# First-hop conversions as an addition of a PSUM zero, and norms with broadcast operands in PSUM, in a two-layer graph network

**Profile.** How to read it: one execution, slowest core, us unless ns; L and a number is a source line. 1 busy time by engine, 2 the same in 40 slices (tenths; PEclk the granted TensorE clock), 3 DMA queues, 4 the chain that set the end, 5 groups by cost and what they waited for, 6 DMA issues and landing times.

```text
span 9937.9 us, 125640 instructions
## 1 busy us (share of the span) xinstructions
PE 5524.2 (56%) x39252; PEld 4364.7 (44%) x39253; DVE 4060.4 (41%) x9268; ACT 2703.4 (27%) x3084; POOL 6327.4 (64%) x6293
## 2 busy tenths in 40 slices
PE   4566655555555666666500000039407687769999
PEld 2444443434434444444300000039307575559998
DVE  3655544444444655555540000014203355535555
ACT  1222222222222222222100000026204342246766
POOL 2777777777777777777787777778777777000000
PEclk9756555555555566655555555569758787779999
DMA  5777411111111111111111000026204342246655
GB/s 169 255 247 248 158 36 35 36 35 35 36 35 35 36 35 34 36 35 34 41 39 42 0 0 0 0 64 174 73 0 132 106 119 70 86 124 183 191 183 168
DMA packets 658793, 836.21 MB, mean 84 GB/s; under 512 B 295468, under 2 KB 521160, under 8 KB 657872
## 3 DMA queue, kind: packets, MB, share of 16 engines
q1 hardware_dynamic: 430816, 721.24, 23.2%
q0 software_dynamic: 200800, 103.24, 5.8%
q10 hardware_dynamic: 27018, 9.90, 0.4%
HBM read 604.47 MB, written 229.32 MB: 84 GB/s over the span
## 4 chain that ended last, share of the span: by engine, by line
POOL 58%; issue 19%; PE 16%; DVE 3%; SPq 2%; DMA 1%; ACT 0%; DVEq 0%; POOLq 0%; ACTq 0%
POOL arena L761 29%; POOL counts L775 29%; PE bank L1088 8%; PE compared L1088 4%; PE sums L1088 2%; DVE added L1451 2%; SPq L656 1%; SPq L657 1%; DMA digits<-H 1%; DVE arena L1446 1%; PE bank L979 0%; PE bank L990 0%; SPq L555 0%; PE bank L987 0%; DVE H L1451 0%
## 5 line engine op out<-in xcount | busy, mean ns | idle before, releaser
L775 POOL DMA_INDIRECT counts<-weight,cell x3125 | 3293.7, 1054 | 953.5 <-issue 953.5
L761 POOL DMA_INDIRECT arena<-node_rows,idx x3125 | 2998.0, 959 | 1090.6 <-issue 952.2
L891 ACT ACTIVATE arena<-arena 128x1792 bf16<-128x1792 uint8 x864 | 1462.8, 1696 | 2957.6 <-DMA arena<-counts 2314.3
L1088 PE MATMUL compared<-arena 128*128 (+1 forms) x6944 | 1191.0, 255 | 1932.0 <-DVE arena L1446 1891.5
L1446 DVE CAST arena<-arena 128x1792 bf16<-128x1792 uint8 x854 | 934.0, 1100 | 2829.9 <-DMA arena<-counts 2278.0
L1088 PE MATMUL bank<-arena 128*128 (+1 forms) x13888 | 1523.5, 256 | 0.0
L1088 PEld LDWEIGHTS compared<-arena 128*128 128x128 bf16 x6944 | 647.5, 101 | 1964.7 <-issue 1870.6
L1088 PEld LDWEIGHTS bank<-arena 128*128 128x128 bf16 x13888 | 1253.2, 102 | 10.7
L857 ACT ACTIVATE H<-bank 128x512 bf16<-128x512 f32 x500 | 253.3, 507 | 3339.6 <-DVE bank L1356 3339.4
L1356 DVE TENSOR_TENSOR bank<-bank,arena 128x512 f32<-128x512 f32 x500 | 293.6, 587 | 1800.0 <-DMA arena<-node_rows,idx 1459.9
L1044 PE MATMUL bank<-b2e,ones_b 3*128 3x512 bf16 x500 | 249.1, 498 | 1072.2 <-DVE H L1366 1072.2
(11 more groups left out here) (223 smaller groups left out, 4908.8 us busy)
## 6 DMA issues: line engine op xcount, KB each, us to landing
arena<-counts SPq DMA_DIRECT2D x1736, 224.0 KB
counts<-X SPq DMA_DIRECT2D x124, 1568.0 KB
arena<-in_edge_attr SPq DMA_DIRECT2D x125, 448.0 KB
arena<-node_rows,idx POOLq DMA_INDIRECT x3125, 2.5
counts<-weight,cell POOLq DMA_INDIRECT x3125
arena<-hop_parts SPq DMA_DIRECT2D x248, 48.0 KB, 1.8
hop_parts<-OH ACTq DMA_DIRECT2D x14, 672.0 KB, 4.4
digits<-H SPq DMA_DIRECT2D x12, 781.2 KB
```

Source lines behind the costliest of these rows:

```text
L761: e.indirect_dma_start(out=rows[:, q, k, :], out_offset=None, in_=node_rows, in_offset=bass.IndirectOffsetOnAxis(ap=idx[:, q, k:k + 1], ax ...
L775: e.indirect_dma_start(out=put_to, out_offset=bass.IndirectOffsetOnAxis(ap=cell[:, t:t + 1], axis=0), in_=weight[:, t:t + 1], in_offset=No ...
L891: nc.scalar.activation(ring[:, a, :, :], raw[:, a, :, :], ACT.Copy).then_inc(s_conv[a], 1)
L1088: mm = nc.tensor.matmul(o, ring[:, a, b, :], moving, start=False, stop=False)
```

**Starting point.**

- median of 3 runs: 9923.74 us (9919.83 to 9924.2)
- the profiled execution's own time: 9939.66 us
- its span, first to last instruction: 9937.9 us
- POOL busy: 6327.4 us (64%), 6293 instructions
- PE busy: 5524.2 us (56%)
- DVE busy: 4060.4 us (41%)
- ACT busy: 2703.4 us (27%)
- puts, line 775: 3125, 3293.7 us busy
- gathers, line 761: 3125, 2998.0 us busy
- DVE conversions, line 1446: 854, 934.0 us busy, 1100 ns each
- granted TensorE clock, mean: 0.664 of full speed

**Reference program.**

```
# layer 0: messages from a small network on nodes and edges
x_t = mlp(x);  e_t = mlp(edge_attr)
agg = segment_sum(x_t[src] * e_t * dp_scale, dst)
x1 = layernorm(x + layernorm(x + agg * res_w) * gamma + beta)

# layer 1: two hops over the graph with self loops
deg = in-degree by dst (plus 1);  w = deg**-0.5
h = x1
for _ in range(2):
    h = segment_sum(w[row] * w[col] * h[col], row)   # row = src, col = dst
out = layernorm(x1 + h @ W.T + b)
```

**Patch.** Two PSUM uses are added, both in `last_bank`, which is free at these times. In the norms, the mean, the reciprocal deviation, `dinv`, gamma and beta are held in PSUM, the large subtraction and products read their broadcast operand there, and the square is taken by ACT into `H`. In the first hop, DVE's conversions are no longer copies: they add a zero, read from a 128-column strip of PSUM, to the bytes. The strip is set to zero after all 62 pairs of rows are copied. The second hop's conversions stay as they are.

```
+        mean_p, std_p, dinv_p = (last_bank[:, n * B:(n + 1) * B] for n in range(3))
+        gam_p, bet_p = (last_bank[:, 3 * B + n * D:3 * B + (n + 1) * D] for n in range(2))
+        zero_p = last_bank[:, 512 - P:512]
...
-            def deviation(n):
+            def deviation(n, to):
                 e.wait_ge(s_var, n + 1)
-                nc.scalar.activation(std[:, :], var[:, :], ACT.Sqrt).then_inc(s_dev, 1)
-            for n in range(3):
-                deviation(n)
+                nc.scalar.activation(to, var[:, :], ACT.Sqrt).then_inc(s_dev, 1)
+            deviation(0, std[:, :])
+            for n, t in ((1, U), (2, X)):
+                e.wait_ge(s_centred, n)
+                nc.scalar.activation(H, t[:, :, :], ACT.Square).then_inc(s_square, 1)
+                deviation(n, std_p)
...
-            def norm(t, to, squares, n):
-                link(nc.vector.tensor_reduce(mean[:, :], t, AX.X, ALU.add))
-                link(nc.vector.tensor_scalar(mean[:, :], mean[:, :], 1.0 / D, None, ALU.mult))
-                link(nc.vector.tensor_tensor(t, t, spread(mean[:, :]), ALU.subtract))
-                link(nc.vector.tensor_tensor(squares, t, t, ALU.mult))
-                link(nc.vector.tensor_reduce(var[:, :], squares, AX.X, ALU.add))
+            def norm(t, to, n):
+                link(nc.vector.tensor_reduce(mean_p, t, AX.X, ALU.add))
+                link(nc.vector.tensor_scalar(mean_p, mean_p, 1.0 / D, None, ALU.mult))
+                nc.vector.tensor_tensor(to, t, spread(mean_p), ALU.subtract).then_inc(s_centred, 1)
+                e.wait_ge(s_square, n)
+                link(nc.vector.tensor_reduce(var[:, :], H, AX.X, ALU.add))
...
-                link(nc.vector.reciprocal(std[:, :], std[:, :]))
-                link(nc.vector.tensor_tensor(to, t, spread(std[:, :]), ALU.mult))
+                link(nc.vector.reciprocal(std_p, std_p))
+                link(nc.vector.tensor_tensor(to, to, spread(std_p), ALU.mult))
...
+            link(nc.vector.tensor_copy(gam_p, gam[:, :]))
+            link(nc.vector.tensor_copy(bet_p, bet[:, :]))
...
+            link(nc.vector.tensor_copy(dinv_p, dinv[:, :]))
+            norm(U[:, :, :], U[:, :, :], 1)
+            link(nc.vector.tensor_tensor(U[:, :, :], U[:, :, :], gam_p.unsqueeze(1).to_broadcast(wide), ALU.mult))
+            link(nc.vector.tensor_tensor(U[:, :, :], U[:, :, :], bet_p.unsqueeze(1).to_broadcast(wide), ALU.add))
             link(nc.vector.tensor_tensor(U[:, :, :], U[:, :, :], X[:, :, :], ALU.add))
+            norm(U[:, :, :], X[:, :, :], 2)
+            link(nc.vector.tensor_tensor(U[:, :, :], X[:, :, :], spread(dinv_p), ALU.mult))
...
-                        nc.vector.tensor_copy(ring[:, a, :, :], raw[:, a, :, :]).then_inc(s_conv[a], 1)
+                        if h == 0:
+                            i = nc.vector.tensor_tensor(ring[:, a, :, :], raw[:, a, :, :],
+                                                        zero_p.unsqueeze(1).to_broadcast([P, BG, P]), ALU.add)
+                        else:
+                            i = nc.vector.tensor_copy(ring[:, a, :, :], raw[:, a, :, :])
+                        i.then_inc(s_conv[a], 1)
...
+            e.wait_ge(s_rows_in, ROW_PAIRS)
+            link(nc.vector.memset(zero_p, 0.0))
```

More of the change, by code:

```diff
@@ L343, in gnn_two_layers @@
         s_var = sem("variance_made")
+        s_centred = sem("rows_centred")
+        s_square = sem("rows_squared")
         s_dev = sem("deviation_made")
@@ L1420, in _ @@
             link(nc.vector.tensor_tensor(dinv2[:, :], dinv[:, :], dinv[:, :], ALU.mult))
-            norm(U[:, :, :], U[:, :, :], H[:, :, :], 1)
-            link(nc.vector.tensor_tensor(U[:, :, :], U[:, :, :], gam[:, :].unsqueeze(1).to_broadcast(wide), ALU.mult))
-            link(nc.vector.tensor_tensor(U[:, :, :], U[:, :, :], bet[:, :].unsqueeze(1).to_broadcast(wide), ALU.add))
+            link(nc.vector.tensor_copy(dinv_p, dinv[:, :]))
+            norm(U[:, :, :], U[:, :, :], 1)
+            link(nc.vector.tensor_tensor(U[:, :, :], U[:, :, :], gam_p.unsqueeze(1).to_broadcast(wide), ALU.mult))
+            link(nc.vector.tensor_tensor(U[:, :, :], U[:, :, :], bet_p.unsqueeze(1).to_broadcast(wide), ALU.add))
             link(nc.vector.tensor_tensor(U[:, :, :], U[:, :, :], X[:, :, :], ALU.add))
-            norm(U[:, :, :], X[:, :, :], H[:, :, :], 2)
-            link(nc.vector.tensor_tensor(U[:, :, :], X[:, :, :], spread(dinv[:, :]), ALU.mult))
+            norm(U[:, :, :], X[:, :, :], 2)
+            link(nc.vector.tensor_tensor(U[:, :, :], X[:, :, :], spread(dinv_p), ALU.mult))
             def make_parts(h, ig):
```

**Estimate beforehand.** POOL, issuing indirect puts, was taken to bound the kernel up to the third segment's opening. Gains of 182 us there, less 39 + 3 + 3, gave -137 us: 9787 us against the median of 9923.74, range 9760 to 9840.

**Effect.** The kernel now needs 1.3% less time.

The changed kernel takes 9790.57 us (median of 3 runs, 9788.53 to 9791.1) against 9923.74: a ratio of 0.9866, with a 95% interval of 0.9844 to 0.9889, so 133 us or 1.3% less. The forecast was 9787, in a range of 9760 to 9840. The profiled execution took 9791.1 us, its span is 9789.3.

What follows compares the result with a forecast made beforehand.

Steps and rivals of the forecast that it cites:

- Norms, 51 us: In the norms, nine of 11 large two-operand DVE instructions stop holding up POOL's puts, 5.67 us each: 51 us gained.
- openings, near 7371 and 7723: First conversions of the second and third segments were expected near 7371 and 7723 in the changed kernel's trace.
- The first two segments' conversions, 78.9 and 51.8 us: Puts beside 168 and 112 conversions in segments one and two lose their whole excess: 78.9 and 51.8 us gained.
- Behind the third opening, 39 + 3 us: Segments three to eight lose 39 us by bare first conversions, plus 3 us by late slots in the third segment.
- 42 x 0.93: 42 groups in segments three to eight each wait 0.93 us longer for their bare first conversion: +39 us.
- The work of the first two segments: The second segment's work ends 3 us late, after the puts; the first's growth, under 60 us, is covered.
- the slip of 0.6 a round: In a group, each round of loads through the ring slots was to take 0.6 us longer than PE's 4.62.
- 2.02 + 3.2 = 5.2: Round time in us: a 2.02 conversion plus 3.2 until its slot returns, midway between readings of 3.52 and 2.80.
- (a): Rival: DVE's growth shows in every round, in the second segment and behind it; -89 us, 9835 us; 15%.
- (b): Rival: tensor_tensor stops POOL even with a PSUM operand, about 1.33 us per conversion, no norms gain; 10210 us; 4%.
- (c): Rival: only the norms' gain fails, as tensor_tensor would not stall descriptor writing; -86 us, 9838 us; 2%.
- (d): Rival: nothing slips and other waits catch up to half of the bare first conversions; 9762 to 9781 us; 9%.

Runs made afterwards that it cites:

- version 4: The changed kernel, but the zero is added only in the first two segments and the first hop casts from the third on; 9737.15 us, ratio 0.9811.
- version 5: The changed kernel, but the zero is added in the first segment only and segments two to eight are cast; 9793.3 us, ratio 0.9866.
- Version 2: The kernel before with only the norms changed; every conversion stays a cast and there is no strip of zeros; 9870.62 us, ratio 0.9946.
- Version 1: The kernel before with only the first hop's conversions changed to adding the zero from PSUM, norms as before; 9842.75 us, ratio 0.9915.
- version 3: The changed kernel with the added zero read from an SBUF tile instead of PSUM, nothing else different; 10130.25 us, ratio 1.0205.
- version 6: The changed kernel, but from the third segment on slot 0 of each group's first round is cast, all others add the zero; 9738.8 us, ratio 0.9811.

**Why the prediction was right, point by point.**

**What bounds.** The puts up to the third opening, and nothing of POOL after it: shown by versions 4 and 5. The same zero is worth 56 us in the second segment and loses 53 behind the opening.

**Norms, 51 us.** Version 2 gives 51. In the traces the first opening comes 66.6 us earlier, but 11.7 of these arise before the norms (the last gather begins at 4896.07, where it was 4907.80). That and the rest of the surplus are the profiled execution of before, whose POOL was slower throughout: its puts had a period of 1.2755 us in the earlier trace rows, and the eight from 6699.31 to 6709.49 in the changed kernel's trace have 1.2725. Over some 5900 gathers and puts that is about 17 us, near the 16 between that execution and the median. Version 1 bears this out. Its code is that of the kernel before through the edge phase and the norms, yet its last gather begins at 4898.64, 9 us earlier than before. DVE's timeline of version 1 at the first opening:

```profile
6612.33 3.95 DVE L1448 TENSOR_TENSOR arena<-arena,sums 128x1792 bf16<-128x1792 uint8 x2 [1308.34 <-DMA arena<-counts]
```

The changed kernel opens 55.5 us ahead of that, 2.6 of them from before the norms, so the norms are worth 53 us by these two traces and 52 by the medians (9842.75 and 9790.57). No run parts the seven PSUM operands from the two squares that ACT took. The prediction shifted the median by the difference and so lost nothing by the slower execution; only its openings, near 7371 and 7723, came 18 and 20 us early.

**The first two segments' conversions, 78.9 and 51.8 us.** The stretches are 80.7 and 52.1 us shorter. That one operand in PSUM leaves POOL alone was taken from one short instruction in the edge phase; the puts of 968 ns and version 3 show it for this one.

**The price of a conversion.** 2.02 us by interpolation, 2019 ns measured.

**Behind the third opening, 39 + 3 us: right in kind, 10 us short.** It grew by 52. The step that was mis-sized is "42 x 0.93": version 6 shows that the bare first conversions carry all of the growth, so one of them is worth 52 / 42 = 1.24 us. And the 3 us for slots in the third segment were none: in version 6, where all other slots still add the zero, that segment takes 194.4 us, against 194.3 before. What lies beside the 0.93 is PE's clock. PE's busy time by group of one round, kernel before, then the changed kernel (from:to, length, PE busy with count, weight loads, granted clock); every stretch holds 56 products:

```profile
8352.00:8365.60 13.60, 6.55 (x56) 6.12 (x56) 0.75 0.23 69
8365.60:8379.30 13.70, 6.54 (x56) 6.13 (x56) 0.75 0.24 67
```
```profile
8180.70:8194.80 14.10, 6.13 (x56) 5.75 (x56) 0.74 0.22 67
8194.80:8210.40 15.60, 7.55 (x56) 7.04 (x56) 0.72 0.19 59
8210.40:8225.00 14.60, 6.63 (x56) 6.19 (x56) 0.73 0.19 64
```

and PE's timeline in the first of these groups of the changed kernel:

```profile
8183.06 1.49 PE L1098 MATMUL bank<-arena 128*128 128x192 bf16 x8
...
8186.59 0.82 PE L1098 MATMUL bank<-arena 128*128 128x192 bf16 x8
```

A group starts after PE has stood idle, at half the full clock (eight products in 1.49 us, granted clock 0.50 from 8183 to 8185), and the clock rises within it (eight in 0.82, granted clock 1.00 from 8186.6). Before, most groups took 13.6 or 13.7 us and their 56 products 6.55; now groups of 14.1, 15.6 and 14.6 follow each other, with products of 6.13, 7.55 and 6.63 us: 6.77 in the mean, 0.22 more. With 0.93 that is 1.15 us. The 28 groups of one round grew by 1.14 (14.87 us between first conversions in the mean, where it was 13.73), and in version 6 they are back at 13.6. The 14 groups of the third and fourth segments grew by the remaining 20 us, 1.4 each, and of the same two parts. All of PE's work in the stretch, first these 14 groups and then the other 28, kernel before, then the changed kernel (from:to, length, PE busy with count, granted clock, and two columns of DMA that are not needed here):

```profile
7903.40:8228.10 324.70, 278.82 (x2548) 0.83 0.42 120
8228.10:8612.40 384.30, 293.97 (x1966) 0.75 0.25 75
```
```profile
7704.90:8049.70 344.80, 284.15 (x2548) 0.81 0.39 113
8049.70:8466.00 416.30, 300.50 (x1972) 0.73 0.23 70
```

The same work, but for six small instructions at an edge, keeps PE busy for 5.3 and 6.5 us more at a lower granted clock. With 42 x 0.93 = 39 that is 51 of the 52 us. In version 6 PE is busy for 571.8 us in this stretch, no more than the 572.8 of before. That the clock's rise and the group's length stand in some fixed relation is suggested by this, not shown.

**The work of the first two segments.** The second's work was to grow from 326.4 to about 352 us and end 3 us after the puts; it took 339.3 (7353.17 to 7692.5) and DVE stood idle for 10.47 us at the third opening. The slip was too large. DVE's timeline of the changed kernel inside a group of the first segment:

```profile
6733.30 2.02 DVE L1460 TENSOR_TENSOR arena<-arena,sums 128x1792 bf16<-128x1792 uint8 x1 [0.39 <-DMA arena<-counts]
...
6738.16 2.02 DVE L1460 TENSOR_TENSOR arena<-arena,sums 128x1792 bf16<-128x1792 uint8 x1 [0.40 <-DMA arena<-counts]
...
6743.01 2.02 DVE L1460 TENSOR_TENSOR arena<-arena,sums 128x1792 bf16<-128x1792 uint8 x1 [0.45 <-DMA arena<-counts]
```

Here a slot comes round in 4.86 and 4.85 us, which is quick: over all groups of the first two segments a round, from one conversion of slot 0 to the next, takes 5.05 us in the mean. In the kernel before it took 4.69. The step that failed is the slip of 0.6 a round: it was 0.36. The 5.2 of "2.02 + 3.2 = 5.2" was near the 5.05, but 3.2 came from a reading that does not hold: I took 3.52 us in the earlier trace rows for the load's own time. In the kernel before, PE ended DVE's wait before nearly half of the conversions behind a group's first round (119 of 252), so what stood between a conversion's end and the next in its slot, 3.63 us in the mean, was often PE's pace. In the changed kernel a load ends 203 of these waits and PE 19, and the return is 3.05 us in the mean, 2.84 in the rows above. So the longer conversion used up spare time first and then slowed the round. By the prediction's own sum a group of eight rounds grows by 7 x 0.36 - 1.4 + 0.93 = 2.05 us, seven of them by 14; the second segment's work grew by 12.9. What sets the loads' pace was not tried.

Together: 10 us too little behind the opening and 3 too much ahead of it, which would make 130 us less. The forecast was 137 and the medians say 133; the last 3 us are within the spread of the runs.

**The rivals.** (a) would have kept the growth in every round: version 6 rules it out behind the opening, and ahead of it the second segment's work grew by 13 us, not 52. (b) was wrong of an operand in PSUM and right of one in SBUF, at 1.15 us a stop where it said 1.33: it is version 3. (c) falls with versions 2 and 3. (d) expected 20 to 39 us behind the opening; it was 52, so nothing of the bare conversions was caught by other waits.

**What to carry to other kernels.**

When the engine that issues indirect transfers is the bound, look at what the neighbour runs beside it: a slower DVE instruction that leaves POOL alone can be worth more than a fast one that stops it, and one operand in PSUM was enough here to make the difference. Use the slow form only as far as the issuer is on the path, and behind that the fast one, above all where an engine waits for a single conversion. That split gave 9737 us here, where the change as it stood gave 9791.

**What the runs showed that I had not expected.**

The time from the end of a conversion to the next one in its slot is no constant of the load: in the first two segments it fell from 3.63 to 3.05 us in the mean when the conversion became 0.93 us longer, and the round grew by 0.36 alone. And 0.93 us of delay ahead of a group of products cost 1.2: PE spent more of the group at half clock (in the groups shown, 6.77 us for 56 products instead of 6.55). With the delay gone, so was the surplus.
